# A 256-step recurrence on TensorE: input products of four steps at once, more spare columns, a new order of two chains

### What does this kernel compute?

```python
def _L3_conv_ref(x, W2, b2, W1, b1):
    # column y of the skewed image is x[h, y - h]: row h comes into play at step h
    i2s = jnp.einsum('oc,bchy->bohy', W2, skewed) + b2[None, :, None, None]
    xs = jnp.moveaxis(i2s[:, :, :, :w], 3, 0)
    W1_prev, W1_cur = (W1[:, :, 0], W1[:, :, 1])

    def step(carry, xt):
        pc, ph = carry
        ph_shift = jnp.pad(ph, ((0, 0), (0, 0), (1, 0)))[:, :, :-1]
        s2s = jnp.einsum('oc,bch->boh', W1_prev, ph_shift) + jnp.einsum('oc,bch->boh', W1_cur, ph) + b1[None, :, None]
        g = xt + s2s
        o, f, i = three groups of jax.nn.sigmoid(g[...])
        gg = jnp.tanh(g[:, 3 * bo:4 * bo])
        nc = f * pc + i * gg
        nh = o * jnp.tanh(nc)
        return ((nc, nh), nh)
    _, hs = jax.lax.scan(step, (c0, c0), xs)      # w = 256 steps, each on h = 256 rows
    return jnp.moveaxis(hs, 0, -1)
```

### What does the change do?

In the single chain the input products of four steps (from step 120 on, of two) come from one matmul for each pair of gates and piece of rows, written ahead into the bank of the next group; the hidden products add to the slice of their own step. After each step `ahead` multiplies 480 to 832 columns of `ones` (before: 512, or 256 past 128 rows), and 192 or 128 columns in the first 56 steps with two chains (before: none). The image is loaded in parts of rows with a semaphore each. With two chains the order of ScalarE's and VectorE's operations is new: the second chain's shifted copy is computed on VectorE, the first chain's stays on ScalarE.

```diff
...
+EDGE = 120
...
+THIRD = 160
...
-        through = vals[:, 1, 1]
-        spare = vals[:, 1, 0]
+        through = vals[:, 0, 1]
+        spare = vals[:, 1, 1]
...
+        def single(t):
+            j = t // BATCH if t < EDGE else EDGE // BATCH + (t - EDGE) // 2
+            tau, n = t % (BATCH if t < EDGE else 2), rows(t)
+            return [sums[:, j % 2, k, tau * n:(tau + 1) * n] for k in range(2)]
...
-            for half in range(2):
-                for k in range(HALF // PART):
-                    load(sp, half, PART * k, PART * (k + 1), CW, W, rest_loaded[half])
+            for k in range(HALF // PART):
+                for half in range(2):
+                    load(sp, half, PART * k, PART * (k + 1), CW, W, rest_loaded[k])
...
+            def ahead(n):
+                calls = -(-n // WARM)
+                for _ in range(calls):
+                    warm(n // calls)
             pe.wait_ge(cleared, 1)
-            for _ in range(5):
+            for _ in range(6):
                 warm(WARM)
 
             pe.wait_ge(wx_ready, 1)
             for k in range(2):
                 ins = nc.tensor.matmul(through[:, k:k + 1], tile(wx[0], k), st[:, 0:1], start=True, stop=True)
             ins.then_inc(mean_through, 1)
+            warm(WARM // 2)
...
+            def loads(t):
                 if t == 0:
                     pe.wait_ge(first_loaded, 16 * NB)
                 if t == EARLY:
                     for half in range(2):
                         pe.wait_ge(block_loaded[half], 16 * NB)
-                if t == CW:
-                    for half in range(2):
-                        pe.wait_ge(rest_loaded[half], N_REST)
+                if t >= CW and (t - CW) % PART == 0 and (t - CW) // PART < HALF // PART:
+                    pe.wait_ge(rest_loaded[(t - CW) // PART], N_REST)
+            def input_piece(to, t, steps, k, r0, a, b):
+                half = a // HALF
+                used = LOW if t < EARLY else slice(0, P)
+                x0 = (a - HALF * half) * (WX - 1) + PAD + t - HALF * half
+                x = img[used, x0:x0 + (b - a) * (WX - 1)].rearrange("p (r w) -> p w r", w=WX - 1)[:, 0:steps]
+                nc.tensor.matmul(to[:, :, a - r0:b - r0], tile(wx[half], k)[used], x, start=a == r0, stop=True, skip_group_check=True)
+            starts = [*range(0, EDGE, BATCH), *range(EDGE, ALONE, 2)]
+            def pieces(j):
+                t = starts[j]
+                n, steps = rows(t), BATCH if t < EDGE else 2
+                cut = [(0, HALF), (HALF, n)] if n > HALF else [(0, n)] if n <= HALF // 2 else [(0, n // 2), (n // 2, n)]
+                each = [[(k, a, b) for a, b in cut] for k in range(2)]
+                if len(cut) == 2 and steps == BATCH:
+                    each = [[(k, a, b)] for k in range(2) for a, b in cut]
+                return t, n, steps, each
+            def issue(j, turn):
+                t, n, steps, each = pieces(j)
+                if turn == 0:
+                    loads(t)
+                    for k in range(2):
+                        if j >= 2:
+                            pe.wait_ge(gates_ready[k][0], starts[j - 1])
+                for k, a, b in each[turn]:
+                    to = sums[:, j % 2, k, 0:steps * n].rearrange("p (s r) -> p s r", s=steps)
+                    input_piece(to, t, steps, k, 0, a, b)
+            def input_sums(c, t, r0, r1):
+                loads(t)
                 for k in range(2):
-                    if c == 0 and t:
-                        pe.wait_ge(gates_ready[k][0], done(0, t - 1))
-                    if c == 1 and t > ALONE:
-                        pe.wait_ge(gates_ready[k][1], done(1, t - 1))
-                    for half in range(2):
-                        a, b = max(r0, HALF * half), min(r1, HALF * (half + 1))
-                        if a >= b:
-                            continue
-                        x0 = (a - HALF * half) * (WX - 1) + PAD + t - HALF * half
-                        x = img[used, x0:x0 + (b - a) * (WX - 1)].rearrange("p (r w) -> p r w", w=WX - 1)[:, :, 0]
-                        nc.tensor.matmul(sums[:, c, k, a - r0:b - r0], tile(wx[half], k)[used], x, start=a == r0, stop=False)
-            def hidden_sums(c, t, r0, r1):
+                    pe.wait_ge(gates_ready[k][c if t > ALONE else 0], done(c if t > ALONE else 0, t - 1))
+                    to = sums[:, c, k, 0:r1 - r0].rearrange("p (s r) -> p s r", s=1)
+                    input_piece(to, t, 1, k, r0, r0, r1)
+            def hidden_sums(to, c, t, r0, r1):
...
-                    nc.tensor.matmul(sums[:, c, k, 0:r1 - r0], tile(wh, k), hid[:, (t - 1) % RING, r0:r1],
-                                     start=False, stop=True).then_inc(sums_ready[k][c], 1)
-            for t in range(STEPS):
+                    nc.tensor.matmul(to[k], tile(wh, k), hid[:, (t - 1) % RING, r0:r1],
+                                     start=False, stop=True, skip_group_check=True).then_inc(sums_ready[k][c], 1)
+            for turn in range(len(pieces(0)[3])):
+                issue(0, turn)
+            for j, t0 in enumerate(starts):
+                _, n, steps, _ = pieces(j)
+                each = pieces(j + 1)[3] if j + 1 < len(starts) else []
+                for tau in range(steps):
+                    t = t0 + tau
+                    hidden_sums(single(t), 0, t, 0, n)
+                    gap = steps // len(each) if each else 0
+                    busy = gap and tau % gap == 0
+                    if busy:
+                        issue(j + 1, tau // gap)
+                    if n <= 40:
+                        ahead(640 if busy else 768)
+                    elif n <= HALF // 2:
+                        ahead(512 if busy else 832)
+                    else:
+                        ahead(544 if n <= 96 else 480)
+            for t in range(ALONE, STEPS):
                 for c, r0, r1 in chains(t):
                     input_sums(c, t, r0, r1)
-                    hidden_sums(c, t, r0, r1)
-                if t + 1 < ALONE:
-                    warm(WARM if rows(t) <= HALF else WARM // 2)
+                    hidden_sums([sums[:, c, k, 0:r1 - r0] for k in range(2)], c, t, r0, r1)
+                if t < ALONE + 32:
+                    ahead(192)
+                elif t < ALONE + 56:
+                    ahead(128)
...
-                nc.scalar.activation(vals[LOW, c, 1, 0:r1 - r0], cell[:, r0:r1], ACT.Tanh, scale=0.5).then_inc(tanh_ready[c], 1)
-            def shifted(c, t, r0, r1):
-                h, to = hid[:, t % RING], r1 + more(t, r1)
-                act.wait_ge(low_ready[c], t + 1 - ALONE)
-                nc.scalar.copy(h[HIGH, r0 + 1:to + 1], h[LOW, r0:to]).then_inc(high_ready[c], 1)
+                nc.scalar.activation(vals[LOW, c, 0, 2 * THIRD:2 * THIRD + r1 - r0], cell[:, r0:r1], ACT.Tanh, scale=0.5).then_inc(tanh_ready[c], 1)
+            def shifted(t):
+                h = hid[:, t % RING]
+                act.wait_ge(low_ready, t + 1 - ALONE)
+                nc.scalar.copy(h[HIGH, 1:HALF + 1], h[LOW, 0:HALF]).then_inc(high_ready[0], 1)
 
             for t in range(ALONE):
-                gates(0, t, 0, rows(t))
+                first_gates(single(t)[0], 0, t, 0, rows(t))
+                last_gates(single(t)[1], 0, t, 0, rows(t))
                 tanh_of_cell(0, t, 0, rows(t))
             for t in range(ALONE, STEPS):
-                gates(0, t, 0, HALF)
+                n = rows(t) - HALF
                 if t > ALONE:
-                    shifted(1, t - 1, HALF, rows(t - 1))
+                    tanh_of_cell(1, t - 1, HALF, rows(t - 1))
+                first_gates(sums[:, 0, 0, 0:HALF], 0, t, 0, HALF)
+                last_gates(sums[:, 0, 1, 0:HALF], 0, t, 0, HALF)
+                first_gates(sums[:, 1, 0, 0:n], 1, t, HALF, rows(t))
                 tanh_of_cell(0, t, 0, HALF)
-                gates(1, t, HALF, rows(t))
-                shifted(0, t, 0, HALF)
-                tanh_of_cell(1, t, HALF, rows(t))
-            shifted(1, STEPS - 1, HALF, H)
+                last_gates(sums[:, 1, 1, 0:n], 1, t, HALF, rows(t))
+                shifted(t)
+            tanh_of_cell(1, STEPS - 1, HALF, H)
...
+            def second_hidden(t):
+                dve.wait_ge(tanh_ready[1], done(1, t))
+                new_hidden(LOW, 0, 1, t, HALF, rows(t))
+                new_hidden(HIGH, 1, 1, t, HALF, rows(t)).then_inc(high_ready[1], 1)
             for t in range(ALONE, STEPS):
                 if t > ALONE:
-                    new_hidden(1, t - 1, HALF, rows(t - 1))
+                    second_hidden(t - 1)
+                old_part(0, t, 0, HALF)
+                new_part(0, t, 0, HALF)
                 new_cell(0, t, 0, HALF)
-                new_hidden(0, t, 0, HALF)
+                old_part(1, t, HALF, rows(t))
+                free(t)
+                dve.wait_ge(tanh_ready[0], done(0, t))
+                new_hidden(LOW, 0, 0, t, 0, HALF).then_inc(low_ready, 1)
```

(73 more changed lines are left out.)

### Where does the old version spend its time?

The page is one execution under the profiler, slowest core; times in us unless marked ns, Lnnn a source line. Parts: engine busy times, 40 slices in busy tenths (PEclk is TensorE's granted clock), DMA queues, the critical chain, the costliest instruction groups (busy, mean ns, idle before and its releaser), DMA issues.

```text
span 1524.7 us, 17276 instructions; the slowest of 8 cores (1499.7 to 1524.7 us)
## 1 busy us (share of the span) xinstructions
PE 1284.0 (84%) x5920; PEld 828.7 (54%) x5920; DVE 685.1 (45%) x2269; ACT 555.3 (36%) x1624; POOL 441.1 (29%) x412
## 2 busy tenths in 40 slices
PE   0596995743799999969999988888899999989993
PEld 0232332332544433345676655557799999977762
DVE  4345222364726542222223345555555555566662
ACT  0121221404442312211122233333366666677772
POOL 0121120003511111003433455444433333334442
PEclk9997998775989999965555599999955555599997
DMA  9697897969754458649921030301202001201204
GB/s 196 148 317 206 189 336 200 245 133 194 148 146 120 114 142 201 155 78 194 183 32 24 1 55 1 56 1 23 34 1 43 13 1 17 39 1 26 31 0 56
DMA packets 267097, 156.39 MB, mean 103 GB/s; under 512 B 158752, under 2 KB 258656, under 8 KB 266976
## 3 DMA queue, kind: packets, MB, share of 16 engines
q1 hardware_dynamic: 210240, 86.05, 29.1%
q10 hardware_dynamic: 46400, 35.14, 8.8%
q0 software_dynamic: 10368, 34.09, 8.3%
HBM read 70.56 MB, written 50.59 MB: 79 GB/s over the span
## 4 chain that ended last, share of the span: by engine, by line
PE 34%; DVE 10%; ACT 9%; issue 2%; POOL 0%; DMA 0%; SPq 0%; DVEq 0%; POOLq 0%
PE sums_ls L1176 15%; PE sums_ls L1163 11%; PE vals_ls L1129 7%; ACT vals_ls L1198 4%; DVE hid_ls L1283 3%; DVE ig_ls L1265 3%; DVE cell_ls L1268 3%; ACT vals_ls L1206 3%; ACT gate_ls L1201 2%; DVE vals_ls L1262 1%; ACT hid_ls L1211 0%; POOL chunk_ls L1321 0%; DMA st_ls<-stats 0%; DVE wx L1252 0%; DVE hid_ls L1287 0%
## 5 line engine op out<-in xcount | busy, mean ns | idle before, releaser
L1163 PEld LDWEIGHTS sums_ls<-img_ls,wx 128*128 128x128 f32 (+1 forms) x1568 | 327.3, 258 | 107.4 <-issue 84.1
L1163 PE MATMUL sums_ls<-img_ls,wx 128*128 128x128 f32 (+18 forms) x1568 | 377.6, 378 | 0.5 <-DVE bias L1256 0.3
L1176 PE MATMUL sums_ls<-hid_ls,wh 128*128 128x128 f32 (+18 forms) x1472 | 321.2, 353 | 46.4 <-DVE hid_ls L1283 25.5
L355 PE MATMUL cps_l<-xb_l,wf_l 128*64 128x512 f32 x744 | 336.0, 606 | 0.0
L1176 PEld LDWEIGHTS sums_ls<-hid_ls,wh 128*128 128x128 f32 x1472 | 265.9, 254 | 115.4 <-DVE hid_ls L1283 44.3
L1321 POOL TENSOR_SCALAR chunk_ls<-hid_ls 64x512 f32<-64x512 f32 (+15 forms) x98 | 135.7, 1385 | 493.0 <-ACT hid_ls L1211 243.2
L1198 ACT ACTIVATE vals_ls<-sums_ls,bias 128x128 f32<-128x128 f32 (+18 forms) x368 | 114.9, 312 | 266.0 <-PE sums_ls L1176 260.7
L1129 PE MATMUL vals_ls<-ones_ls,wh 128*128 128x512 f32 (+1 forms) x296 | 202.2, 776 | 7.3 <-POOL ones_ls L1305 7.3
L1262 DVE SCALAR_TENSOR_TENSOR vals_ls<-vals_ls,cell_ls 64x128 f32<-64x128 f32 (+18 forms) x368 | 93.5, 254 | 245.8 <-ACT vals_ls L1198 238.5
L503 ACT ACTIVATE oc_l<-cps_l,nb_l 128x512 f32<-128x512 f32 x128 | 87.7, 687 | 313.0 <-PE cps_l L355 243.7
L353 PE MATMUL cps_l<-xa,wf_l 128*64 128x512 f32 x384 | 180.3, 619 | 3.4 <-issue 2.9
(11 more groups left out here) (160 smaller groups left out, 884.2 us busy)
## 6 DMA issues: line engine op xcount, KB each, us to landing
x<-oc_l ACTq DMA_DIRECT2D x252, 128.0 KB, 3.0
xb_l<-xa POOLq DMA_DIRECT2D x64, 258.0 KB, 4.9
xb_l<-xa_l POOLq DMA_DIRECT2D x64, 258.0 KB, 3.8
out_dram<-chunk_ls SPq DMA_DIRECT2D x30, 512.0 KB, 9.4
img_ls<-x SPq DMA_DIRECT2D x16, 896.0 KB, 19.1
xa<-in_x_dram SPq DMA_DIRECT2D x32, 256.0 KB, 11.4
xa_l<-in_x_dram SPq DMA_DIRECT2D x32, 256.0 KB, 15.7
xa<-x SPq DMA_DIRECT2D x8, 1024.0 KB, 27.9
```

The costliest lines, as they stand in the source:

```text
L355: ins = nc.tensor.matmul(cps[2 * C:P, b], wf[u][:, dw], copy_b[:, :, dw:dw + W], **f)
L1163: nc.tensor.matmul(sums[:, c, k, a - r0:b - r0], tile(wx[half], k)[used], x, start=a == r0, stop=False)
L1176: nc.tensor.matmul(sums[:, c, k, 0:r1 - r0], tile(wh, k), hid[:, (t - 1) % RING, r0:r1], start=False, stop=True).then_inc(sums_ready[k][c], 1)
```

### How long did it take before?

| engine | busy, us | share of the span |
|---|---|---|
| PE | 1284.0 | 84% |
| PE weight load | 828.7 | 54% |
| VectorE | 685.1 | 45% |
| ScalarE | 555.3 | 36% |
| GpSimd | 441.1 | 29% |

### What was predicted before the run?

The prediction took TensorE's granted clock of 0.50 to set most of the 256-step recurrence's length. From 1528 us, terms of -77, -46 and -5 us, with some 8 us given back by late loads, left 1408 us, range 1385 to 1465.

### Did it help?

Change in run time: -9.2%.

The changed kernel takes 1384.88 us (median of 4 runs, 1382.36 to 1391.3), beside 1526.76 us for the kernel before (1524.72 to 1542.29). The ratio is 0.9081, with a 95% interval of 0.9038 to 0.9124: 142 us faster. The profiled execution took 1391.3 us; its slowest core is core 5, with 1389.4 us.

What follows compares the result with a forecast made beforehand.

Steps and rivals of the forecast that it cites:

- Term 1: Single chain before 870 us: clock at 1.00 from the first steps, 58 steps from 202 to 125 us, -77 us.
- Term 2: Image loads: now late relative to the faster steps, they give back some 8 us of the gain.
- Term 3: Two chains, some 60 slow steps: at full clock from 3.82 to about 3.05 us each, -46 us.
- Term 4: Two chains, 52 fast steps: reordered tanh and second chain's copy on VectorE give perhaps 0.1 us each, -5 us.
- The way to slower: Clock stays 0.50: added columns cost 0.9 us in some 60 early steps, 0.7 in 56 later; about 1610 us; slower 0.04.

### Why was the prediction right, and where its terms were off?

The prediction was 1408 us within 1385 to 1465, faster with a chance of 0.93. The kernel takes 1384.88 us: the direction and the main mechanism were right. The gain of 142 us is 22 us more than the 120 us forecast, which puts the time 0.12 us below the range. By stretches the 22 us are some 12 us more from the steps behind step 200, 8 us that the loads did not cost, and 4 us in the two terms on the slow steps, less 2 us that the stretches add up to beyond the measured difference.

**The main cause is TensorE's granted clock.** Before, on core 1, it stood at 0.50, which is 1.2 GHz, from about 670 to 870 us and from 1106 to 1334 us, and PE (TensorE's matmuls), busy 70.00 of the 70 us from 800 to 870 us and 223.09 of the 228 us of the second stretch, set the length of each step. After the change, on core 5, it is at 1.00, which is 2.4 GHz, from 691 us to the end of the steps. The first 56 steps take 121.5 instead of 199.8 us and steps 144 to 200 take 163.7 instead of 212.7 us (medians of the 8 cores): 127 of the 142 us lie in the two stretches where the clock had been down.

Four comparisons separate the clock from the rest.
- Core 4 of the kernel before held the full clock over nearly all of its first 24 steps, with the old code, and took 50.4 us for them. The changed kernel takes 50.3 us, the other cores before 85.6 to 91.5 us. So the clock alone is worth the 40 us there.
- With the new spare columns alone on the kernel before, core 5 kept the full clock through steps 24 to 56 and took 72.0 us for them. The changed kernel takes 71.2 us, the kernel before, at 0.50, 109.3 us.
- With the new order of the two chains put back to the old one and the spare columns kept, the four cores whose clock stayed up took 183.5 us for steps 144 to 200. So of the 49.0 us gained there about 29 us go with the clock and 20 us with the order.
- With the new order kept and the spare columns of the two chains left out, the clock is down for 171 to 205 us and the kernel takes 1418.01 us.

Added up over all stretches, about 110 us go with the clock and 34 us with the new order of the two chains. By the Trainium skill (TensorE: Matmul & The Clock Gate, Part 1: The HAM clock gate), "the default state is throttled, and activity releases the throttle". The traces agree that there are two levels, and that the clock came up with more columns or longer matmuls. But being busy did not release it by itself: from 800 to 870 us the kernel before had PE busy 70.00 of 70.00 us, and the clock stayed at 0.50.

**Term 1, the early steps, -77 us.** Measured -78.3 us, so the size was right. The reason given was not the whole of it. It said that the spare columns, 768 instead of 512, would hold the clock, with fewer and longer input matmuls (the bundling) as a help, from the first steps on.
- With the old columns and the bundled input products the first 56 steps take 121.4 us, as in the changed kernel: the bundling suffices. At half clock it also shortens the step that PE sets, from 3.8 to 2.8 us.
- With the new columns and the input products as before, the clock comes up as well, but PE's longer row of work makes the first 24 steps take 59.1 us, and the image is late. Each of the two raises the clock; neither is the one cause.
- The new columns of the single chain matter later: with the old ones throughout it the clock falls as the two chains begin, and the kernel takes 1399.45 us.
- The clock was not up from the first step on every core: core 5 stood at 0.50 for its first six steps.

**Term 2, loads that give back 8 us.** This step was wrong, and it is a condition of term 1. Once the steps are fast, step 32 wants the image earlier than it is there. The change waits for it in parts of rows. With one wait for the whole rest, PE stood still for 35.76 us and the kernel took 1420.69 us, 35.8 us more. The slow clock of before had hidden this: seven of its cores came to step 32 between 780 and 787 us, some 20 us after the image. With the parts nothing was given back (71.2 us for steps 24 to 56, 2.2 us each). The Trainium skill (TensorE: Matmul & The Clock Gate, HAM oscillation — how this bites in real kernels) tells of a kernel whose clock falls again in each wait for a DMA. The trace with one wait agrees, with the clock at 0.50 from 740 to 760 us inside the wait. It shows that the clock is the smaller loss here, one step against 35.76 us of waiting.

**Term 3, slow steps of two chains, -46 us.** Measured -49.0 us for steps 144 to 200, but the split was off, and the size came out right in part by luck. The full-clock step was taken as 3.05 us and is 2.92 us. With the old order it is 3.28 us (183.5 us for 56 steps), so the clock alone would have given 29 us; the other 20 us are the order's, for which the prediction had 0.1 us a step. With the new order but no columns the stretch takes 197.2 us.

**Term 4, the new order, -5 us, 0.1 us a step.** The size was wrong by a factor of three. The fast steps behind step 200 gained 16.9 us, and 13.9 of them are the order's: with the old order and nothing else changed they take 179.0 instead of 165.1 us, 0.25 us a step, and it is 0.35 us a step from 160 to 200. (The other 3 us go with the clock, which before stayed at 0.50 past step 200, on core 1 until 1334 us.) The estimate missed what the next step's products wait for, the first chain's shifted copy on ScalarE. In the old order the second chain's gate was still running ahead of it, and the copy started 0.31 us after the hidden state was written; now that gate is done earlier, and the copy starts 0.04 us after it. With only the second chain's copy on VectorE and everything else in the old order, the kernel takes 1401.22 us, and with the whole old order 1425.95 us, beside 1384.88 us. Part of that is the clock again: with the whole old order four of the eight cores fell to 0.50 at step 144, with the copy moved none did.

**Steps 56 to 144** were given no term; they take 234.0 instead of 233.9 us. At full clock PE idles for the hidden state from VectorE in each step (0.27 us before, at 65 rows), and neither the bundling nor the columns are on that loop.

**The way to slower**, a clock that stays at 0.50 under the added columns and costs some 1610 us, did not come. Its own terms add up to 54 + 39 = 93 us, which is about 1620 us. And its early part left out the bundling, which takes from PE what the columns add: on core 5 of the changed kernel the clock was at 0.50 for 20.5 us, longer than on any other core, and these steps took 3.2 to 3.7 us, beside 3.8 us before. The later part was sized well: with the columns and the old order a two-chain step at 0.50 takes 4.38 us instead of 3.71 us.

### What carries over to other kernels?

Where a chain of small steps shows a busy PE at a granted clock of 0.50, read the step time at either level first: here 3.82 against about 2.1 us was worth more than the reordering, and could be had by fewer, longer matmuls as well as by spare ones. Then ask what the faster stage will want sooner: without the wait in parts 36 of the 78 us would have gone into one wait for the image. In two chains that take turns, look at what stands in the in-order queue ahead of the operation that the next step waits for; 0.27 us there was the whole difference of a step (3.18 against 2.91 us).

### What did the runs show of the hardware?

- The same code on the same chip can run at either clock level: of the 8 cores of the kernel before, core 4 ran its first 24 steps in 50.4 us and the others in 85.6 to 91.5 us. What made core 4 differ was not found.
- Spare columns at full clock cost the loop nothing while they fit (234.0 against 233.9 us in steps 56 to 144). With 25 rows or fewer and separate input products they no longer fit: the first 24 steps took 56.7 us on the best core instead of 49.5 us.
- The clock can fall with PE busy throughout: core 4 of the kernel before went from 1.00 to 0.50 at 718 us, PE busy 49.66 of 50 us before it and 26.00 of 26 us behind. What in the array's work decides this was not measured.
